# Refilling the residual buffers one store later and moving the carried tiles in the middle of the output loop of an edge attention

### What does this kernel compute?

```python
h = jnp.maximum(_layernorm(x, axis=-1), 0.0)
x = x + _L1_gnn_ref(h, W_lin, W_val, a, W_out, adj, src, dst)
# _L1_gnn_ref
Xq = (H @ W_lin.T).reshape(bt, n, h, dh)
Xv = (H @ W_val.T).reshape(bt, n, h, dh)
e = jnp.einsum('behd,hd->beh', leaky_relu(Xq[:, src] + Xq[:, dst]), a) + log(A0[src, dst] + EPS)
attn = segment_softmax(e, src)          # written out with segment_max and segment_sum in the reference
Y = segment_sum(attn[..., None] * Xv[:, dst], src)
return Y.reshape(bt, n, d) @ W_out.T
```

### What does the change do?

In the loop of eight stores, the fetch of step h + 3 behind store h (h = 1 to 4) becomes the fetch of step h + 2 behind store h (h = 2 to 5). The three copies (`lin_hi`, `lin_lo`, `vals`), which were issued behind the last store in all quarters but the last, are issued behind store 4 and the fetch that follows it.

```diff
                     for h in range(NH):
                         sp.wait_ge(sem["x2_done"], NH * q + h + 1)
                         sp.dma_start(halves_of(NJ * q + h // KD, h), x1[h % NR][:, :, :]).then_inc(x1_moved[h % NR], 16)
-                        if h >= 1 and h + 3 < NH:
-                            fetch(q, h + 3)
-                    if not last:
-                        w, lw = AHEAD * GT, (AHEAD + 1) * GG
-                        for v in (lin_hi, lin_lo):
-                            ahead, now = (f32(v[:, n * P:(n + 1) * P]).rearrange("p (s c) -> p s c", c=SLOTS)[:, :, 0:lw]
-                                          for n in (1, 0))
-                            sp.dma_start(now, ahead).then_inc(sem["moved"], 16)
-                        sp.dma_start(vals[:, 0:w, :], vals[:, QT:QT + w, :]).then_inc(sem["moved"], 16)
+                        if h >= 2 and h + 2 < NH:
+                            fetch(q, h + 2)
+                        if not last and h == NH // 2:
+
+
+                            w, lw = AHEAD * GT, (AHEAD + 1) * GG
+                            for v in (lin_hi, lin_lo):
+                                ahead, now = (f32(v[:, n * P:(n + 1) * P]).rearrange("p (s c) -> p s c", c=SLOTS)[:, :, 0:lw]
+                                              for n in (1, 0))
+                                sp.dma_start(now, ahead).then_inc(sem["moved"], 16)
+                            sp.dma_start(vals[:, 0:w, :], vals[:, QT:QT + w, :]).then_inc(sem["moved"], 16)
```

### What does the profiler show before the change?

One profiled execution on the slowest core, in us unless ns is written; L12 is line 12 of the kernel. 1 busy time (PEld: TensorE's weight loads), 2 busy tenths in 40 slices (PEclk: granted clock), 3 DMA queues, 4 the chain that ended last, 5 costly groups with the idle time before them and its releaser, 6 DMA issues. The chain is left out here.

```text
span 2154.6 us, 33706 instructions
## 1 busy us (share of the span) xinstructions
PE 2002.4 (93%) x12342; PEld 1630.1 (76%) x12342; DVE 1272.4 (59%) x2675; ACT 983.4 (46%) x1659; POOL 226.2 (10%) x203
## 2 busy tenths in 40 slices
PE   6998999999999999999997899999998888794998
PEld 6997888888899999888885447566665766574887
DVE  7453665445445555555644675666654677774886
ACT  2544554333333443323323563636453245663785
POOL 1000000000011111010111620101100010200000
PEclk9999999999999999999998999999999899996999
DMA  3201001000100000001004222315140311000232
GB/s 113 74 5 40 0 0 40 0 0 0 39 1 0 0 0 24 7 1 78 0 1 155 82 85 68 122 41 159 50 149 1 98 58 39 12 19 30 79 108 79
DMA packets 83053, 100.05 MB, mean 46 GB/s; under 512 B 8976, under 2 KB 75152, under 8 KB 80656
## 3 DMA queue, kind: packets, MB, share of 16 engines
q1 hardware_dynamic: 82960, 98.79, 14.1%
HBM read 61.78 MB, written 33.55 MB: 44 GB/s over the span
## 5 line engine op out<-in xcount | busy, mean ns | idle before, releaser
L669 ACT ACTIVATE b_gate<-b_pG,b_bias 128x512 f32<-128x512 f32 (+1 forms) x504 | 304.0, 632 | 369.3 <-PE b_pG L54 368.4
L52 PE MATMUL b_pG<-b_xshi,b_whi 128*128 128x512 f32 (+1 forms) x1008 | 369.7, 367 | 6.8 <-DVE b_xslo L726 6.3
L54 PE MATMUL b_pG<-b_xshi,b_wlo 128*128 128x512 f32 (+1 forms) x1008 | 370.1, 367 | 0.0
L53 PE MATMUL b_pG<-b_xslo,b_whi 128*128 128x512 f32 (+1 forms) x1008 | 369.6, 367 | 0.0
L722 DVE CAST b_xshi<-HT 128x512 fp32r<-128x512 f32 (+3 forms) x144 | 59.7, 456 | 275.7 <-PE b_pG L54 275.5
L52 PEld LDWEIGHTS b_pG<-b_xshi,b_whi 128*128 128x128 f32 x1008 | 189.8, 188 | 36.3 <-DVE b_xslo L726 6.4
L53 PEld LDWEIGHTS b_pG<-b_xslo,b_whi 128*128 128x128 f32 x1008 | 189.8, 188 | 28.7
L54 PEld LDWEIGHTS b_pG<-b_xshi,b_wlo 128*128 128x128 f32 x1008 | 189.8, 188 | 27.7
L54 PE MATMUL b_pG<-b_hshi,b_wlo 128*128 128x512 f32 (+1 forms) x576 | 206.9, 359 | 0.0
L53 PE MATMUL b_pG<-b_hslo,b_whi 128*128 128x512 f32 (+1 forms) x576 | 206.2, 358 | 0.0
L52 PE MATMUL b_pG<-b_hshi,b_whi 128*128 128x512 f32 (+1 forms) x576 | 206.0, 358 | 0.0
(11 more groups left out here) (341 smaller groups left out, 3976.8 us busy)
## 6 DMA issues: line engine op xcount, KB each, us to landing
a_xt<-in_x SPq DMA_DIRECT2D x16, 512.0 KB, 5.9
h_scratch<-HT SPq DMA_DIRECT2D x4, 2048.0 KB, 7.6
l_x<-in_x SPq DMA_DIRECT2D x16, 512.0 KB, 4.0
l_w<-h_scratch SPq DMA_DIRECT2D x16, 512.0 KB, 5.2
x_scratch<-l_x SPq DMA_DIRECT2D x16, 512.0 KB, 3.1
c_x<-x_scratch SPq DMA_DIRECT2D x32, 256.0 KB, 3.8
x_scratch<-c_x SPq DMA_DIRECT2D x32, 256.0 KB, 2.9
l_x<-x_scratch SPq DMA_DIRECT2D x16, 512.0 KB, 3.9
```

Of the source, the lines that this page charges most:

```text
L52: nc.tensor.matmul(out, w_hi, x_hi, start=first, stop=False)
L53: nc.tensor.matmul(out, w_hi, x_lo, start=False, stop=False)
L54: return nc.tensor.matmul(out, w_lo, x_hi, start=False, stop=last)
L669: nc.scalar.activation(gate[s][:, g, 0:plan.n], pG[s][:, g, 0:plan.n], SIG[g], bias=bias[:, plan.p - 1, 2 * g + s:2 * g + s + 1])\
```

### What were the times without the change?

| | |
|---|---|
| time, median of 3 runs | 2155.37 us (2152.98 to 2156.39) |
| the profiled execution's own time | 2156.39 us |
| its span in the profile | 2154.6 us |
| busy PE | 2002.4 us (93%) |
| busy DVE | 1272.4 us (59%) |
| busy ACT | 983.4 us (46%) |
| busy POOL | 226.2 us (10%) |
| DMA | 100.05 MB, mean 46 GB/s |

### What happened to the run time?

Run time went up by 0.73%.

| | before | after |
|---|---|---|
| time, median | 2155.88 us (2152.98 to 2156.48) | 2173.36 us (2170.74 to 2174.76) |
| the profiled execution's own time | 2156.39 us | 2172.95 us |
| its span | 2154.6 us | 2171.2 us |

The medians of the table differ by 17.5 us. The ratio is 1.0073, 95% interval 1.0059 to 1.0085, which is some 16 us; over 20 executions of the changed kernel the time ran from 2166.09 to 2174.76 us. So the changed kernel is slower by 16 to 17.5 us, nearly three times the 6 us that were forecast, and its median is above the range.

A forecast was written before the change was run, and what follows sets the result against it. The prediction took the quarter ends as paced by TensorE and VectorE steps of 2.25 us, with data late only once. It summed +5.4 + 2 - 1.1, rounded down to +6 us, giving 2161.0 us, range 2154.0 to 2168.5.

The forecast's parts named there:

- The stage: End of each edge attention quarter, some 20 us four times: TensorE sums and projects, VectorE's add_out follows, one step every 2.25 us.
- the 1.1 us to be given back: Before add_out, data was late only once in all four quarters; removing that wait gives back at most about 1.1 us.
- Each fetch one store later, +2 us: Fetches 4 to 7 leave one store later; fetch 4 arrives 0.1 to 0.5 us late; 2 us over four quarters.
- Fetch 7 late by 1.7 to 3.4 us: Fetch 7, behind store 5 and three copies, leaves about 1340.3 and lands 1343.8 to 1345.5; add_out 7 began at 1342.10.
- the best case: Early end of fetch 7's predicted arrival: landing 3.5 us after issue, as if alone, at 1343.8.
- 1 to 2.7 us of it pass on, 1.8 us for each quarter: After 0.66 us of slack, fetch 7's lateness delays VectorE's next add and TensorE's projection: about 3 x 1.8 = 5.4 us.
- the first term: Fetch 7's lateness passed on behind add_out 7 in the three quarters with copies: about 3 x 1.8 = 5.4 us.
- The other side: Copies pass quickly on idle DMA engines, fetch 7 lands within the slack, the 1.1 us wait goes: about 2154 us.

### Why the change cost nearly three times what was predicted

**The main cause.** The change puts three copies (`lin_hi`, `lin_lo` and the 1 MB copy of `vals`) ahead of the last residual fetch (fetch 7) in the one queue of SyncE. In each of the three quarters that have copies, VectorE's last add_out, which waits for that fetch, comes 4.5 to 5.5 us later than before, and TensorE waits for that add_out. With the copies one store later, behind fetch 7, and all else as in the changed kernel, the time was 2157.69 us, 1.0007 times the kernel before (0.9998 to 1.0017), against 1.0073 for the change. Later fetches alone gave a ratio of 1.0001 (0.9992 to 1.0011), earlier copies alone 0.9996 (0.9987 to 1.0006): only together do they put the copies in front of the fetch.

**The stage, and the 1.1 us to be given back.** The prediction had TensorE and VectorE step at 2.25 us, which the trace shows, and at most 1.1 us of waiting to win, the one wait for a fetch in the kernel before. Its sum took these 1.1 us off, and that part was wrong: in the second quarter, which had that wait, the last add_out waited 5.53 us after the change and 2.94 us with the later fetches alone.

**Each fetch one store later, +2 us: about right in the trace.** The 2 us were the upper end of the prediction's own 0.1 to 0.5 us for each of four quarters. In the three quarters with copies the seventh add_out came 2.3 us later in all (first to seventh add_out 14.12, 14.43 and 13.94 us, before 13.48, 13.36 and 13.36), and the last quarter, with no copies, lost 0.75 us. In the time less of it shows: the ratio of 1.0001 (0.9992 to 1.0011) with the later fetches alone leaves this term at most about 2 us.

**Fetch 7 late by 1.7 to 3.4 us: right mechanism, the size failed.** The last add_out came 4.5 to 5.5 us late (time from first to last add_out, after less before), 14.6 us over the three quarters. Of these 2.3 us were there at the seventh add_out, and 12.3 us, 4.1 for each quarter, came in front of the last one. With the copies behind fetch 7 that last interval was 3.3 us longer than before over the three quarters, so some 9 of the 12.3 us are the copies ahead of the fetch. The estimate had fetch 7 issued at 1340.3 and landed by 1345.5 at the latest, on the time axis of the kernel before. The changed kernel's loop ran 0.90 us earlier, so its issue at 1340.33 is 1341.2 on that axis, mostly because the first copy's issue took 1.43 us and not 0.64, and store 5's 0.59 us and not 0.37. Its landing took 5.4 us from issue, where the best case had counted 3.5: the copy landed at about 1343.8 us and the fetch 1.9 us behind it, which is 1346.6 on the axis of the kernel before. With the copy of vals cut to an eighth, and the same number of DMAs ahead, the lateness summed over three quarters fell from 14.6 to 8.5 us and the time to 2161.09 us, so the bytes ahead of the fetch count; how much of the rest is its later issue is not split further. The Trainium skill, page "DMA: Bandwidth & Descriptors", section "Queues, rings and completion order", says that each DMA engine takes the descriptors of one ring in ring order. The trace agrees with it: the 256 KB fetch behind the 1 MB copy took 5.4 us to land, and the median of four such fetches in the kernel before, with no such copy ahead, was 3.5 us.

**1 to 2.7 us of it pass on, 1.8 us for each quarter: this step failed too.** The prediction took 0.66 us of slack, VectorE's idle time before its next add, off the lateness. That slack is real at the full clock: with the copy of vals cut to an eighth, and with TensorE's wait filled, the next piece of vals follows the last add_out after 3.3 us and not the 3.8 to 4.1 us of the kernel before. In the changed kernel it took 4.4 to 4.5 us, since TensorE had stood still for 3.5 to 4.6 us and its granted clock was 0.50 to 0.55 afterwards, the lower level of 1.2 GHz: in the first quarter six matmuls took 2.69 us and not 1.41. With 14 matmuls put into the wait, the clock stayed at 1.00, the six took 1.51 us, and 3.5 us were saved by the trace over three quarters. The time fell by only 2.0 us (2169.44 to 2167.48) with overlapping intervals; the size in the time stays unsure, while the fall of the clock and its end by the filling are shown. The Trainium skill, page "TensorE: Matmul & The Clock Gate", section "What's actually happening", says that an idle TensorE is set back to 1.2 GHz and that activity releases it. The trace agrees, by 0.52 after the wait and 1.00 again at 1351 us.

**The sum.** Forecast: 5.4 + 2 - 1.1, taken as 6 us. By the trace, in the same terms: 12.3 us for fetch 7 and 1.5 us behind the last add_out, together 13.8 and not 5.4; 2.3 + 0.75, about 3 and not 2; and nothing given back. That makes 16.9 us against a span that grew by 16.6 us. Of the 8.4 us that the first term lacked, 4.9 are the lateness of fetch 7 and 3.5 the slack, which became a loss. The close fit to the span owes something to chance: in the two kernels with later fetches and no copies ahead of fetch 7 the same count gives 4.7 and 4.6 us, while their spans grew by 2.1 and 2.5 us.

**The other side.** The prediction's faster case, in which the copies pass quickly and fetch 7 lands within the slack behind them, did not come about in any of the three quarters. A time near it, 2155.46 us against 2156.73, came with the earlier copies alone, where fetch 7 stands ahead of them; the wait of 1.1 us stayed there too (1.0 us). The order of the issues, not the idle DMA engines, decides it.

### What carries over to other kernels?

Before moving a bulk copy that nobody waits for into a loop, look at what the same queue must issue behind it: here the next transfer that somebody waited for paid for the copy's issue and for its transfer. With the urgent transfer ahead of it the same copy cost no measurable time (ratio 0.9996, 0.9987 to 1.0006). When a wait of several microseconds is estimated for TensorE, read the granted clock of the stretch behind such a wait, and add what its matmuls lose at the lower clock: here 1.2 to 1.3 us for six matmuls of 128x512.

### What did the runs show of the hardware?

- In the changed kernel, waits of TensorE of 3.5 to 4.6 us were followed by a granted clock of 0.50 to 0.55 and by matmuls of 128x512 that started 0.43 us apart, against 0.24 us before. Behind waits of 1.5, 1.9 and 2.5 us, in the kernels with a small copy of vals, with later fetches alone and with the copies behind fetch 7, the granted clock was 1.00 and six such matmuls took 1.50 us.
- A DMA's issue on SyncE's queue is not a constant: the first copy of 48 KB, right behind a fetch, took from 0.64 to 2.06 us to issue in the kernels that issue it inside the loop. The fetch of 256 KB behind the copies took 1.16, 2.24 and 0.94 us to issue behind the 1 MB copy in the changed kernel, and 0.40 to 0.44 us where the copy was cut to 128 KB.
- A copy of 1 MB within SBUF during the loop did not slow VectorE's add_outs where no fetch stood behind it: with earlier copies alone the waits before add_out were 8.7, 5.8 and 1.0 us, against 8.7, 5.8 and 1.1 us before, and the first to last add_out took 15.01, 15.04 and 14.80 us, against 15.03, 15.17 and 14.91.
